# An attention and expert kernel of two layers: earlier loads of x, line tables without a copy, routing in pieces, rank products in halves of one bank

## What was changed

The last three quarters of x are loaded ahead of the second layer's weights. The lines of the position bias are stored once; the tables are loaded in reversed partition order of the line (a stride of one element) and turned by GpSimd as it copies them, and this happens in step 0 and not in step 1. The slots for layer 0 are filled by copies of x. GpSimd's first memsets wait for the first normalised tokens. The normalisation of the tokens moves from VectorE to ScalarE (VectorE makes its scale and shift), and the middle part of queries and keys from VectorE to GpSimd. Four experts of layer 0 run in a step, in steps 5 and 6 with the rest of the last one in step 7, and the first normalisation of layer 1 is put in the last step. The routing of layer 1 is cut in more pieces, at other places. The gate is made a step earlier, in a third buffer. The rank products of a unit are made bank by bank: each bank has its own signal, its own reduction of 512 columns and its own wait.

```diff
+            sp.dma_start(X[:, 2 * ST:NT, :], x_tiles[:, 2 * ST:NT, :]).then_inc(x_last, 16)
...
-                                 bass.AP(tensor=scr_line.tensor,
-                                         offset=scr_line.offset + (a * H + h2) * BLK * (LINE + 1) + BLK - 1,
-                                         ap=[[LINE, BLK], [2 * BLK * (LINE + 1), PAIRS], [1, T]])).then_inc(done, 16)
+                                 bass.AP(tensor=scr_line.tensor, offset=scr_line.offset + (a * H + h2) * LINE,
+                                         ap=[[1, BLK], [2 * LINE, PAIRS], [1, T]])).then_inc(done, 16)
 
             spread(0)
             load(0)
-            sp.dma_start(X[:, 2 * ST:NT, :], x_tiles[:, 2 * ST:NT, :]).then_inc(x_rest, 16)
             spread(1)
             load(1)
 
+            x_rows = x.rearrange("b t d -> (b t) d")
+
             def fill_slots(first, rows):
 
-                sp.dma_start(x_slots[first:first + rows, :].rearrange("(a p) d -> p a d", p=P),
-                             spread_over(ones_sq, [[P, P], [0, rows // P], [1, D]])).then_inc(spare_in, 16)
-
+                sp.dma_start(x_slots[first:first + rows, :].rearrange("(p a) d -> p (a d)", p=P),
+                             x_rows[0:rows, :].rearrange("(p a) d -> p (a d)", p=P)).then_inc(spare_in, 16)
+
+            sp.wait_ge(lines_done, 1)
+            sp.dma_start(scr_line.rearrange("a h c -> h a c"), lines).then_inc(lines_in, 16)
...
-                if s in (1, 2):
-                    fill_slots((s - 1) * B * T // 2, B * T // 2)
                 if s == 0:
-                    sp.wait_ge(lines_done, 1)
-                    for a in range(2):
-                        sp.dma_start(bass.AP(tensor=scr_line.tensor, offset=scr_line.offset + a * H * BLK * (LINE + 1),
-                                             ap=[[BLK * (LINE + 1), H], [LINE + 1, BLK], [1, LINE - 1]]),
-                                     bass.AP(tensor=tables[:].tensor, offset=tables[:].offset + a * LINE,
-                                             ap=[[4 * TW, H], [0, BLK], [1, LINE - 1]])).then_inc(lines_in, 16)
-                if s == 1:
-                    sp.wait_ge(lines_in, 32)
-                    load_table(query_table, 1, query_table_in)
-                    load_table(key_table, 0, key_table_in)
+                    sp.wait_ge(lines_in, 16)
+                    load_table(turned_key, 0, key_table_in)
+                    load_table(turned_query, 1, query_table_in)
                 if s + 2 < NS:
                     load(s + 2)
+                if s < 2:
+                    fill_slots(s * B * T // 2, B * T // 2)
...
+            pool.wait_ge(xn_done, 1)
             for u in range(VB):
...
+                    pool.wait_ge(rest_done, 2 * step + n + 1)
+                    pool.tensor_copy(parts[w][:, 1, :], rest[w][:]).then_inc(mid_done, 1)
...
+            def backward(t):
+
+                return bass.AP(tensor=t.tensor, offset=t.offset + T - 1, ap=[t.ap[0], [T, PAIRS], [-1, T]])
+
+            def split_tables():
+
+                pool.wait_ge(key_table_in, 32)
+                pool.tensor_copy(key_table, backward(turned_key)).then_inc(table_step, 1)
                 pool.wait_ge(query_table_in, 32)
-                pool.tensor_copy(query_parts[:, 0], query_table).then_inc(table_step, 1)
                 pool.wait_ge(table_step, 1)
-                pool.tensor_tensor(query_table, query_table, query_parts[:, 0], ALU.subtract).then_inc(table_step, 1)
+                pool.tensor_copy(query_parts[:, 0], backward(turned_query)).then_inc(table_step, 1)
                 pool.wait_ge(table_step, 2)
-                pool.tensor_copy(query_parts[:, 1], query_table).then_inc(table_step, 1)
+                pool.tensor_tensor(turned_query, turned_query, backward(query_parts[:, 0]), ALU.subtract).then_inc(table_step, 1)
+                pool.wait_ge(table_step, 3)
+                pool.tensor_copy(query_parts[:, 1], backward(turned_query)).then_inc(table_step, 1)
...
                 if s == 3:
-                    scatter0(0, NT // 2)
+                    scatter0(0, 8)
                     low(s + 2)
+                    scatter0(8, 16)
                 if s == 4:
-                    scatter0(NT // 2, NT)
+                    scatter0(16, 24)
+                    low(s + 2)
+                    scatter0(24, NT)
...
+                if step >= 2:
+                    dve.wait_ge(xn_done, step - 1)
+                dve.tensor_tensor(rstd[:, step % 2], rstd0[:], newton[:], ALU.mult).then_inc(newt, 1)
                 dve.wait_ge(newt, 4 * step + 4)
-                for t in range(ST):
-                    last = dve.tensor_scalar(normal_tile(step, t), tokens(step, t),
-                                             moments[:, t, 0:1], rstd[:, t:t + 1], ALU.subtract, ALU.mult)
-                last.then_inc(xn_done, 1)
+                dve.scalar_tensor_tensor(out=shift[:, step % 2], in0=moments[:, :, 0], scalar=-1.0, in1=rstd[:, step % 2],
+                                         op0=ALU.mult, op1=ALU.mult).then_inc(normal_at, 1)
...
-                    dve.wait_ge(rest_done, 2 * step + n + 1)
-                    dve.tensor_copy(parts[w][:, 1, :], rest[w][:]).then_inc(mid_done, 1)
...
+                if last:
+                    stream(0)
+                    moments_of(NS)
                 clip(n + 1, 4)
+                if last:
+                    normalise(NS)
...
-            stream(0)
-            moments_of(NS)
-            normalise(NS)
...
             def maxima(m, i):
 
-                dve.wait_ge(ranked, UNITS * m + i + 1)
-                dve.tensor_reduce(out=granules[:, 16 * i:16 * (i + 1)], in_=psS[0][:].rearrange("p a (g c) -> p (a g) c", c=BLK),
-                                  axis=AX.X, op=ALU.max).then_inc(maxed, 1)
+                for w in range(2):
+                    dve.wait_ge(ranked, 2 * (UNITS * m + i) + w + 1)
+                    dve.tensor_reduce(out=granules[:, 16 * i + 8 * w:16 * i + 8 * (w + 1)],
+                                      in_=psS[0][:, w, :].rearrange("p (g c) -> p g c", c=BLK), axis=AX.X, op=ALU.max).then_inc(maxed, 1)
 
...
+                    if u == 0 and at == 4:
+                        choose_both()
...
                         finish(1 - u, n + u - 1)
+                    if ranks:
+                        maxima(m, 3)
+                    if u and at == 3:
+                        choose_first()
                     if u and at == 4:
-                        slots1()
+                        places1()
                     if ahead < 2 * NS:
                         stream(ahead - NS)
                         moments_of(ahead)
-                    if ranks:
-                        maxima(m, 3)
                     add_bias(n + u, 2)
+                    if u and at == 4:
+                        slots_of_experts()
                     if ranks:
                         maxima(m, 4)
                         negate(m)
@@ -1052,11 +1087,15 @@
                     add_bias(n + u, 3)
                     if ahead < 2 * NS:
                         normalise(ahead)
+                    if u == 0 and at == 5:
+                        blocks()
                     add_bias(n + u, 4)
                     if u and at == 3:
-                        choose()
+                        choose_second()
+                    if u and at == 4:
+                        slots1()
                     if u and at == 5:
-                        blocks_and_weights()
+                        weights1()
...
+            def normalise(step):
+
+                act.wait_ge(normal_at, step + 1)
+                for t in range(ST):
+                    last = act.activation(normal_tile(step, t), X[:, step % NS * ST + t, :], ACT.Identity,
+                                          scale=rstd[:, step % 2, t:t + 1], bias=shift[:, step % 2, t:t + 1])
+                last.then_inc(xn_done, 1)
...
 
-                ps = psB if e % 3 == 2 else psA
+                ps = psA if e % 4 < 2 else psB
...
-                    pe.wait_ge(table_step, 3)
-                else:
-                    pe.wait_ge(maxed, UNITS * m + i)
+                    pe.wait_ge(table_step, 4)
                 qb, kb, t0 = qs[n // 2 % 2], ks[n // 2 % 2], n % 2 * T
-                cells = []
-                if i < 4:
-                    for b, at in RANK_BLOCKS:
-                        cells += [(w, pair_of(i, w), b, at) for w in range(2)]
-                else:
-                    cells += [(p % 2, p, 1, p // 2 * P) for p in range(PAIRS)]
-                begun = set()
-                for w, p, b, at in cells:
-                    width = BLK * (b + 1)
-                    for h2 in range(2):
-                        r = BLK * h2
-                        pe.matmul(psS[0][r:r + BLK, w, at:at + width], qb[r:r + HROWS, p, t0 + BLK * b:t0 + BLK * (b + 1)],
```

(110 more changed lines are left out.)

95 lines of the change are left out of this document (55 added, 40 removed).

## What the kernel has to compute

```python
xn = layernorm(x)
# layer 0: 16 heads of 8, causal attention with clipped scores; top-1 experts with 512 slots each
scores = clip(q @ k.T * SCALE, -10, 10) + mask
x = x + (softmax(scores) @ v) @ Wout.T + expert(argmax(xn @ wg)) * gate
xn = layernorm(x)
# layer 1: keys only at 38 offsets behind the query, a bias by offset and head, a gate; top-2 of 8 experts and a shared one
scores = q[n] @ k[n - off] * scale + pos_bias[off, head]      # invalid where n < off
x = x + ((softmax(scores) @ v) * sigmoid(xn @ Wgate.T + bgate)) @ Wout.T + bout \
      + sum(w_e * (gelu(xn @ w1[e] + b1[e]) @ w2[e] + b2[e])) + shared(xn)
```

## Where the time went without the edit

| | |
|---|---|
| median of 3 | 1103.54 us (1099.23 to 1104.59) |
| profiled execution | 1102.16 us, span 1100.4 us, granted TensorE clock 0.843 |
| PE busy | 830.8 us (76%) |
| DVE busy | 614.5 us (56%) |
| ACT busy | 328.5 us (30%) |
| POOL busy | 282.1 us (26%) |
| start to first scores | 0 to 62 us |
| first attention | 62 to 314 us, PE busy 190.3, clock 0.87 |
| turn to the second | 314 to 370 us, PE busy 29.1, clock 0.65 |
| second attention | 370 to 828 us, PE busy 364.3, DVE busy 315.5, clock 0.81 |
| experts of layer 1 | 828 to 1010 us, PE busy 170.5, clock 0.98 |
| last gather and sums | 1010 to 1100 us |

### Profiler output for the unedited kernel

How to read it: one execution, slowest core, us unless ns; L and a number is a source line. 1 busy time by engine, 2 the same in 40 slices (tenths; PEclk the granted TensorE clock), 3 DMA queues, 4 the chain that set the end, 5 groups by cost and what they waited for, 6 DMA issues and landing times.

```text
span 1100.4 us, 25895 instructions
## 1 busy us (share of the span) xinstructions
PE 830.8 (76%) x10514; PEld 622.1 (57%) x10514; DVE 614.5 (56%) x1358; ACT 328.5 (30%) x525; POOL 282.1 (26%) x282
## 2 busy tenths in 40 slices
PE   2176797658954687777899786879777999999980
PEld 1053675436742456555676464666545888887650
DVE  6376668737563377777726777685852222222342
ACT  2052444325422022222212221323232333333330
POOL 5120135643144031201000000577200000001775
PEclk9587888879886568888877897787988999999995
DMA  4968984747216432625041321532011666664222
GB/s 111 202 132 93 222 182 99 173 99 171 62 40 143 107 77 70 126 60 116 3 74 46 60 60 29 121 90 79 20 50 29 188 190 191 192 190 125 72 79 71
DMA packets 113968, 116.76 MB, mean 106 GB/s; under 512 B 12035, under 2 KB 100560, under 8 KB 110800
## 3 DMA queue, kind: packets, MB, share of 16 engines
q1 hardware_dynamic: 106448, 98.58, 38.6%
q0 software_dynamic: 7424, 16.79, 5.4%
HBM read 66.18 MB, written 48.75 MB: 104 GB/s over the span
## 4 chain that ended last, share of the span: by engine, by line
PE 44%; DVE 21%; issue 10%; POOL 10%; DMA 8%; SPq 5%; ACT 1%; DVEq 0%; POOLq 0%; ACTq 0%
PE psN L1483 11%; POOL tables L606 5%; PE psS L1446 5%; PE psS L1680 5%; PE psS L1673 4%; DMA tables<-in_L_ffn_w 4%; PE psN L1865 4%; POOL x_slots L509 3%; DVE granules L919 3%; DVE rden L676 3%; PE psS L1684 2%; DVE wide_all L912 2%; PE psA L1416 2%; PE psA L1395 2%; DMA X<-in_L_attn_x 2%
## 5 line engine op out<-in xcount | busy, mean ns | idle before, releaser
L1307 ACT ACTIVATE wide_all<-wide_all 128x1024 f32<-128x1024 f32 x80 | 84.5, 1057 | 269.4 <-DVE wide_all L912 252.4
L919 DVE TENSOR_REDUCE granules<-psS 128x16 f32<-128x1024 f32 x80 | 97.8, 1223 | 112.2 <-PE psS L1680 87.7
L1483 PE MATMUL psN<-wide_all,vals 128*32 128x192 f32 (+3 forms) x2048 | 132.8, 333 | 26.3 <-issue 14.1
L666 DVE SCALAR_TENSOR_TENSOR wide_all<-wide_all,cap 128x1024 f32<-128x1024 f32 x80 | 100.1, 1267 | 56.8 <-ACT wide_all L1214 56.4
L606 POOL DMA_INDIRECT tables<-y_slots,slots_at x64 | 60.9, 952 | 254.2 <-DMA y_slots<-tables 235.0
L1483 PE MATMUL psN<-wide_all,ones_pad 128*32 128x192 f32 (+3 forms) x2048 | 124.1, 324 | 0.0
L1446 PE MATMUL psS<-qs,ks 48*64 48x256 bf16 (+7 forms) x2048 | 112.8, 251 | 14.5 <-DVE wide_all L912 5.6
L1446 PEld LDWEIGHTS psS<-qs,ks 48*64 48x64 bf16 (+1 forms) x2048 | 91.1, 116 | 44.4 <-issue 20.0
L1673 PE MATMUL psS<-ks,qs 48*64 48x128 bf16 (+3 forms) x1024 | 59.8, 262 | 73.5 <-DVE granules L919 66.8
L1214 ACT ACTIVATE wide_all<-psS 128x1024 f32<-128x1024 f32 x80 | 81.3, 1024 | 73.7 <-PE psS L1446 73.4
L1673 PEld LDWEIGHTS psS<-ks,qs 48*64 48x64 bf16 x1024 | 48.8, 123 | 92.1 <-DVE granules L919 73.7
(11 more groups left out here) (242 smaller groups left out, 1137.3 us busy)
## 6 DMA issues: line engine op xcount, KB each, us to landing
tables<-in_L_ffn_w SPq DMA_DIRECT2D x80, 256.0 KB, 3.1
qs<-scr_q SPq DMA_DIRECT2D x32, 384.0 KB
ks<-scr_k SPq DMA_DIRECT2D x32, 384.0 KB
scr_q<-q_parts SPq DMA_DIRECT2D x32, 192.0 KB
scr_k<-k_parts SPq DMA_DIRECT2D x32, 192.0 KB
tables<-x_slots SPq DMA_DIRECT2D x40, 128.0 KB, 2.3
y_slots<-tables SPq DMA_DIRECT2D x40, 128.0 KB, 3.0
scr_q<-q_parts SPq DMA_DIRECT2D x32, 128.0 KB
```

The source lines that it names most:

```text
L666: dve.scalar_tensor_tensor(out=to, in0=to, scalar=CLIP_LO, in1=top, op0=ALU.max, op1=ALU.min).then_inc(clipped, 1)
L919: dve.tensor_reduce(out=granules[:, 16 * i:16 * (i + 1)], in_=psS[0][:].rearrange("p a (g c) -> p (a g) c", c=BLK), axis=AX.X, op=ALU.max) ...
L1307: act.activation(probs[i], probs[i], ACT.Exp).then_inc(exp_done, 1)
L1483: last = pe.matmul(psN[u][VW * g:VW * (g + 1), to:to + width], stationary, probs[i][:, from_:from_ + width], start=(k == 0 and b == 0 and ...
```

## On the chip

Faster: a run takes 4.6% less time than it did.

The changed kernel takes 1053.47 us (median of 4, 1051.18 to 1054.05) against 1104.07 us of the kernel before on the same chip: a ratio of 0.9543, with a 95% interval of 0.9507 to 0.9579. The forecast of 1048 us, 1015 to 1082, holds it. The profiled execution took 1051.18 us, with a span of 1049.4 us and a granted TensorE clock of 0.862 (0.843 before).

What follows compares the result with a forecast made beforehand. The prediction saw no single engine as the bound: TensorE leads both attentions but stops for single waits, each counting by itself. Terms 12 + 8 + 10 + 17 + 8 = 55 us gave 1048 us, range 1015 to 1082.

Steps and rivals of the forecast that it cites:

- The second attention: TensorE idle 66.8 us for the reduction, VectorE 87.7 for the products; halves 17 us, less VectorE work and routing 8.
- the halves: Second attention: both engines work at once, each of 80 units hiding up to some 0.6 us either side; 17 us.
- less work on VectorE and routing in pieces: Second attention: less VectorE normalising and casts, and routing in pieces, give 8 us.
- The front: Start: memsets wait for first normalised tokens, x is asked for before second-layer weights; 12 of the 22 us go.
- The first attention: TensorE's 8.32 and 5.75 us "issue" gaps amid 48 products: the 64-fold bias-line copy goes, 8 of 14 us.
- The turn to the second attention: From last expert's store to layer 1: with four experts a round the gather falls under the last round; 10 us.
- way to the slow side: ScalarE and GpSimd deliver late, TensorE waits some 4 us in each of 16 rounds; 1112 us; slower 0.06.

## Afterwards

### Why the prediction was right, and where a term was wrong

The forecast was 1048 us, and 1053.5 were measured: of 55 us promised, 50.6 came. The main cause is the second attention, which takes 442.7 us instead of 473.5 and so gives 30.8 us of the 51 that the span lost. Two edits bring most of that, each measured without the other: the rank products in halves (28.9 us when put in alone) and the new order of TensorE's products with the gate a step earlier (14.6). The start gives 14.1.

**The second attention, forecast 25 us, measured 30.8: the mechanism was right, the split into terms was not.** The forecast gave 17 us to the halves, since VectorE and TensorE took turns in one buffer (66.8 and 87.7 us of waits), and 8 to less work on VectorE and routing in pieces, as if they could be added. Several causes overlap instead:

| second attention in the profiled run | us | TensorE idle, us | clock |
|---|---|---|---|
| kernel before | 473.5 | 99.4 | 0.80 |
| with the halves alone | 444.6 | 75.4 | 0.86 |
| with the new order of the products and the earlier gate alone | 458.9 | 102.8 | 0.82 |
| with order, gate and routing in pieces | 453.9 | 98.1 | 0.82 |
| with these and the work taken from VectorE, without halves | 452.2 | 94.4 | 0.83 |
| everything but the routing in pieces | 456.7 | 79.2 | 0.83 |
| everything but the moves off VectorE | 447.7 | 76.9 | 0.83 |
| everything | 442.7 | 72.3 | 0.85 |

The halves bring 28.9 us when put in first and 9.5 when put in last; all the rest together brings 21.3 us without them, and 1.9 behind them. The 1.9 rests on one execution of the kernel with the halves alone, its fastest of four, and an unchanged stretch of that execution differed by 7 us, so it says "little" and not "nothing". By whole times the picture is the same: halves alone 20.8 us by medians (ratio 0.987, 0.979 to 0.995), everything without them at a ratio of 0.964, everything at 0.954. What the forecast did not name was the order of the products with the gate one step earlier, worth 14.6 us alone; the two, and one reduction of VectorE that moved with them, were not told apart. The routing in pieces was worth 5.0 us without halves and 14.0 with them. Why it is worth more with them is not shown: of the 14.0 us, 6.9 are idle time and the rest busy time, and the longest wait of the scores proper with the routing in blocks was 7.9 us with halves and without.

The overlap does not lie in the waits. The halves take 24.0 us off TensorE's idle time when put in first and 22.1 when put in last, but part of it comes back as busy time of the rank products: 138.3 to 155.7 us when put in first, 130.4 to 150.8 when put in last, while one product did not become longer in the mean (251 and 247 ns for those of queries and keys, when put in last). The order and the gate took nothing off the idle time; their 14.6 us are busy time, 374.1 to 356.1. So the forecast, which counted waits only, missed both. The ends of products are modelled in the profile, so the line between busy and idle is rough, and why the rank products are busy longer in halves was not tried.

The clock belongs to this account. In the trace the lower level, 1.2 GHz, comes behind stretches in which TensorE was idle for a large part of the time while VectorE worked, and over the whole stretch the granted clock rose from 0.80 to 0.85; with the halves alone it was 0.86. A group of eight products took 1.08 us at the lower level and a like one 0.64 us at the upper. The Trainium skill, TensorE: Matmul & The Clock Gate, in the section on HAM oscillation, describes a kernel in which TensorE waits for a transfer again and again and starts the next products at the lower clock each time; this trace agrees, with waits for VectorE in the place of transfers: behind such a gap the granted clock was 0.50, and 0.95 in the 4 us after that. How much of the 30.8 us is clock was not measured.

**The front, forecast 12 us, measured 14.1: right.** The load of x had stood 15.24 us on the chain, and a four-column operation of VectorE 6.69 us beside GpSimd's memsets. With only these two things undone in the changed kernel, the first scores began at 61.7 us again, and the span was 14.0 us longer (the ratio says 11): nothing behind them took the gain up. The two were not told apart.

**The first attention, forecast 8 us, measured -0.9: this term failed.** The forecast counted the gaps of TensorE called "issue" as gain. They did shrink, from 14.1 to 2.6 us, in the kernel without the 64-fold copy of the lines (no run put the copy back by itself, so that the copy made them stays an inference). But the way from the first scores to the first scatter took 112.1 us where it had taken 111.1. The table pass of GpSimd was brought forward into the round in which VectorE splits the value bias: eight small operations took 12.5 us instead of 3.5, four of them ending just after a GpSimd operation of 2048 columns did, and TensorE waited 8.5 us behind them. With the splitting in another round the way was 104.0 us; that is 4 to 8 us less than in eight executions with the two side by side (107.7 to 112.3). Behind the first scatter nothing could be gained: from there to the first expert's tokens 66.8 us passed before and 66.7 after, and GpSimd's 32 scatters, 56 us with the parts between them, set this time. TensorE waited 22.3 us for the tokens; with half of the scatters that wait was 3.4 us, the way 50.1 us and the span 16.8 us shorter. The forecast priced TensorE's gaps and did not ask which engine delivers the next thing that TensorE needs.

The -0.9 is the difference of one execution of each kernel, and it is rough. In a kernel equal to the one before up to that point the first attention took 185.3 us and not 177.9, at a granted clock of 0.67 instead of 0.87 between 134 and 160 us; in two kernels equal to the changed one it took 175.2 and 175.3 us and not 178.8. The gain may therefore be some microseconds above the -0.9, and that it fell short of 8 is less sure than why it could.

The Trainium skill, SBUF — State Buffer, in the section on the two separate sides, says that VectorE and GpSimd share a port pair: a VectorE operation of certain kinds, with two inputs in SBUF among them, or a GpSimd operation holds it for the whole instruction while the other is blocked; the trace agrees in time, as an operation on 3 x 128 elements lasts 4.17 us beside a GpSimd one of 4.06, and 0.34 us without it.

**The turn to the second attention, forecast 10 us, measured 5.9 over its parts: right in kind, too high.** The forecast let the gather of the experts' results fall under the last round, so that TensorE's 10.39 us of idling ahead of layer 1 would go. That idling fell to 2.59 us. From the first expert's tokens to the last expert's store the kernel gained 12.0 us, as four experts a round end half a round earlier, and the store to the turning of the next tokens lost 2.3. It then lost 3.8 us up to the first rank product, which the forecast had at nothing. The normalisation over ScalarE is not the reason: with it back on VectorE the way from the last store to the first rank product was 51.1 us against 50.5, and 44.4 before. The gate's product now stands ahead of the projection, and the clock in this stretch was 0.56, 0.69 before; which of these it is was not tried. Nor was the cause of the 12.0 us: that four experts a round bring them was argued from the traces only.

**Moving work off VectorE, part of the 8 us: no net gain.** With normalisation and casts back on VectorE the kernel took 1050.1 us, a ratio of 0.9552 against 0.9543. It was worth 5.0 us in the second attention, but the first scores come 2.9 us later and the first expert's tokens 7.7 us later with it. The forecast's way to the slow side was that ScalarE and GpSimd deliver tokens and parts late in each of 16 rounds; the cost was seen at the front and in the first attention alone, 7.7 us in all and not 4 us a round.

### What to carry to other kernels

Where two engines take turns in one buffer, splitting it in halves with a signal each was worth more here than the overhead of the second reduction, but don't add it to other remedies for the same stretch: ask for each what is left of it when the others are in, and look at busy time and clock beside the waits. Before a gap of the leading engine is priced, look for the engine that makes what it needs next; here a pass of GpSimd over large tables took back most of the 11.5 us of closed gaps, and behind it a chain of scatters set the time. And when a long operation of GpSimd is moved, look at which short operations of VectorE it will then lie beside.

### What the runs showed of the hardware

- A VectorE operation on 3 x 128 elements lasted 4.17 us beside a 4.06 us GpSimd operation on 128 x 2048 elements and 0.34 us without it, and one on 128 x 4 elements lasted 6.69 us beside memsets of GpSimd. The profile counts this as busy time of VectorE, not as idle: it is seen only where an operation's duration is far above that of its equals.
- The two gaps of 8.32 and 5.75 us in the middle of a run of TensorE products stood in a stretch with a DMA share of 0.88 to 0.97; in the changed kernel a stretch at 0.89 had none, and one at 0.66 had two, of 1.26 and 1.36 us. What they wait for stays open.
- Over the second attention the granted clock was 0.80 with 99.4 us of TensorE's idle time in 473.5 us, 0.85 with 72.3 in 442.7, and 0.82 with 102.8 in 458.9: the idle time alone does not tell the clock. In the last of these the longest wait for the reduction was 5.7 us, in the first 10.7.
- Eight products of one kind lasted 1.08 us at a granted clock of 0.50 and 0.64 us at 1.00.
- The same code took 177.9 us in one execution and 185.3 in another; between 134 and 160 us the granted clock was 0.87 in the one and 0.67 in the other.
